# Three pieces of work around the fp16 projection: weights' low parts, subtractions of x, rotary tables

## The edit

It moves work within the streams of DVE and ACT and from one to the other; nothing is left out of the computation. In chunk 0 `low_w` goes from behind `gated(0, 4)` to behind `gated(0, 5)`, with the statistics of the blocks j = 4 and 5 behind it in one call. The second scaling of the rotary tables goes from DVE to ACT. In every chunk but the last, `low_x(c+1, 0)` goes from behind `gated(c, 2)` to the head of block 2, and `low_x(c+1, 1)` from behind `gated(c, 3)` to behind `gated(c, 4)`. On ACT, `copy_x(c+1, 1)` goes ahead of `high(c, 1)` and `silu(c, 2)` in chunks 1 to 6.

```diff
@@ ScalarE
+            def second_scale():
+
+                act.wait_ge(rope_read, CT)
+                for o in range(2):
+                    table = rope_sb[:, :, :, o, :]
+                    act.activation(table, table, ACT.Copy, scale=wunit[:, o:o + 1]).then_inc(rope_scaled, 1)
...
                 high(c, 0)
                 if more:
                     copy_x(c + 1, 0)
+                    if c:
+                        copy_x(c + 1, 1)
                 else:
                     rows(0, 0, 0, 4)
                 high(c, 1)
                 silu(c, 2)
-                if more:
-                    copy_x(c + 1, 1)
                 if c == 0:
+                    copy_x(1, 1)
                     high_w()
                 for j in range(3, KH):
                     silu(c, j)
                     high(c, j - 1)
+                if c == 0:
+                    second_scale()
                 high(c, KH - 1)
@@ VectorE
-            def second_scale():
-
-                dve.wait_ge(rope_read, CT)
-                dve.wait_ge(rope_scaled, 2)
-                dve.wait_ge(wunit_done, 1)
-                scale_rope(wunit)
...
                 for j in range(2, KH):
+                    if c + 1 < NCHUNK and j == 2:
+                        low_x(c + 1, 0)
                     if units:
                         n = units[j - 2]
                         maxima(0, n // 2, n % 2, LEAD_BANK)
-                    if c < 2:
+                    if c < 2 and (c or j < 4):
                         moments(2 * CT + 3 * (CT * c + j - 2), 3)
                     gated(c, j)
-                    if c + 1 < NCHUNK and j in (2, 3):
-                        low_x(c + 1, j - 2)
-                    if c == 0 and j == 4:
-                        low_w()
-                        second_scale()
+                    if c + 1 < NCHUNK and j == 4:
+                        low_x(c + 1, 1)
+                if c == 0:
+                    low_w()
+                    moments(2 * CT + 6, 6)
                 if c < 2:
                     inverse(c + 2, 2 * CT + 3 * CT * c, 2 * CT + 3 * CT * (c + 1))
```

## The computation

```python
xn = _layernorm(x, axis=-1)
# attention: 16 heads of 16; kv is both key and value
q, kv = split(xn @ Wq), split(xn @ Wkv)
q, kv = _apply_rotary(freqs, q) * SCALE, _apply_rotary(freqs, kv)
attn = softmax(einsum('bmd,bnd->bmn', q, kv))
a = merge(einsum('bij,bjd->bid', attn, kv)) @ Wout + bout
# feed-forward: int weights of 256 x 768, times 1/127
h = silu(einsum('bsd,hd->bsh', xn, wg)) * einsum('bsd,hd->bsh', xn, wu)
f = einsum('bsh,dh->bsd', h, wd)
return x + a + f
```

## Baseline

| | |
|---|---|
| time of the profiled execution | 875.66 us |
| its span in the trace | 873.9 us |
| PE busy over the span | 836.4 us (96%) |
| DVE busy | 762.1 us (87%) |
| ACT busy | 692.8 us (79%) |
| granted TensorE clock at 30 to 40 us | 0.92 |
| at 40 to 50 us | 0.74 |
| at 50 to 60 us | 1.00 |
| PE busy in 30 to 40 us | 6.22 us |
| DVE busy in 30 to 40 us | 9.80 us |

### Profiler output for the unedited kernel

The page is one execution under the profiler, slowest core; times in us unless marked ns, Lnnn a source line. Parts: engine busy times, 40 slices in busy tenths (PEclk is TensorE's granted clock), DMA queues, the critical chain, the costliest instruction groups (busy, mean ns, idle before and its releaser), DMA issues.

```text
span 873.9 us, 19473 instructions
## 1 busy us (share of the span) xinstructions
PE 836.4 (96%) x7488; PEld 326.0 (37%) x7488; DVE 762.1 (87%) x936; ACT 692.8 (79%) x1303; POOL 187.2 (21%) x411
## 2 busy tenths in 40 slices
PE   4898999999999999999999999999999999999998
PEld 2465555555433333333333333333333333333334
DVE  6897888788799999999999999999999999999902
ACT  4545445433799999999999999999999999999983
POOL 4523344435210000001111111111111111111210
PEclk9899999999999999999999999999999999999999
DMA  9112110011201111111112211111111221111222
GB/s 316 47 50 78 57 50 27 23 49 49 67 26 28 35 37 27 32 28 27 45 49 55 57 50 50 46 46 45 45 51 51 53 57 49 50 46 46 75 75 79
DMA packets 58498, 47.46 MB, mean 54 GB/s; under 512 B 18189, under 2 KB 48717, under 8 KB 58405
## 3 DMA queue, kind: packets, MB, share of 16 engines
q1 hardware_dynamic: 58404, 46.20, 18.1%
HBM read 28.57 MB, written 16.90 MB: 52 GB/s over the span
## 4 chain that ended last, share of the span: by engine, by line
PE 66%; ACT 24%; DVE 4%; issue 4%; POOL 0%; ACTq 0%; DVEq 0%
ACT arena L972 23%; PE ps L734 20%; PE ps L751 11%; PE ps L716 11%; PE ps L585 7%; PE ps L613 4%; PE ps L759 3%; PE ps L562 2%; PE ps L564 1%; PE ps L563 1%; PE ps L602 1%; PE ps L645 1%; DVE stats L1013 1%; DVE negmax L1137 1%; DVE side L1071 1%
## 5 line engine op out<-in xcount | busy, mean ns | idle before, releaser
L1137 DVE TENSOR_REDUCE negmax<-ps 128x2 f32<-128x1024 f32 x512 | 596.2, 1217 | 31.8 <-PE ps L751 27.7
L972 ACT ACTIVATE arena<-ps 128x512 f32<-128x512 f32 x1024 | 557.8, 595 | 49.4 <-PE ps L716 25.8
L734 PE MATMUL ps<-arena 128*32 128x256 f32 x4072 | 326.5, 392 | 2.2 <-issue 2.0
L716 PE MATMUL ps<-qs,ks 51*128 51x512 f16 x1024 | 198.2, 382 | 9.6 <-ACT arena L972 8.6
L751 PE MATMUL ps<-ks,qs 48*128 48x512 f16 x976 | 190.2, 386 | 0.0
L734 PEld LDWEIGHTS ps<-arena 128*32 128x32 f32 x4072 | 80.3, 107 | 122.6 <-issue 121.5
L751 PEld LDWEIGHTS ps<-ks,qs 48*128 48x128 f16 x976 | 46.7, 92 | 188.5 <-issue 183.2
L899 ACT ACTIVATE side<-ps 128x512 f32<-128x512 f32 x48 | 28.7, 597 | 94.8 <-PE ps L585 94.8
L585 PE MATMUL ps<-arena,side 128*128 128x512 f16 x384 | 89.0, 380 | 0.2
L716 PEld LDWEIGHTS ps<-qs,ks 51*128 51x128 f16 x1024 | 51.6, 93 | 91.5 <-ACT arena L972 53.8
L1299 POOL TENSOR_TENSOR mparts<-rowmax,munit 128x16 f16<-128x16 f32 x32 | 7.6, 238 | 291.8 <-DVE rowmax L1147 291.8
(11 more groups left out here) (101 smaller groups left out, 522.7 us busy)
## 6 DMA issues: line engine op xcount, KB each, us to landing
parts_d<-arena SPq DMA_DIRECT2D x64, 128.0 KB
x_all<-x_dram SPq DMA_DIRECT2D x8, 512.0 KB, 8.8
qs<-parts_d SPq DMA_DIRECT2D x64, 64.0 KB, 1.9
ks<-parts_d SPq DMA_DIRECT2D x64, 64.0 KB, 1.9
o_d<-arena SPq DMA_DIRECT2D x124, 32.0 KB
arena<-o_d SPq DMA_DIRECT2D x24, 128.0 KB
arena<-inv_d SPq DMA_DIRECT2D x48, 64.0 KB
out_dram<-arena SPq DMA_DIRECT2D x24, 128.0 KB, 1.8
```

The source lines that it names most:

```text
L716: mm = pe.matmul(ps[:, score_bank(place(p, kt, 2 * half + a)), :], ks[ring][top:top + ROWS, kt * P:(kt + 1) * P], qs[ring][top:top + ROWS, ...
L734: mm = pe.matmul(ps[32 * j:32 * j + 32, 7, cols], vstage[pl % 2][:, j % 2, kt, :], probs[PER_STEP * (kt % PBUF) + j][:, cols], start=(kt = ...
L972: act.activation(probs[PER_STEP * (kt % PBUF) + j], ps[:, score_bank(place(p, kt, j)), :], ACT.Exp).then_inc(exp_done, 1)
L1137: dve.tensor_reduce(negmax[pl % 2][:, h, :, kt], ps[:, bank:bank + 2, :], AX.X, ALU.max, negate=True).then_inc(max_done, 1)
```

## Measured

The edit hardly moved the run time (-0.47%).

The kernel after takes 872.13 us, the median of 8 runs (871.30 to 875.69); the kernel before takes 877.41 us beside it. The ratio is 0.9953, 95% interval 0.9939 to 0.9967. By the ratio that is 4.1 us gained, where 6.9 us had been summed. A second set of 12 runs gave 0.9950 (0.9932 to 0.9967). All ratios are taken from fast runs; one of ten runs of the kernel with the chunk 0 part alone took 927.36 us at a mean granted clock of 0.852, a slower state that the others don't show, and is left out of its ratio.

What follows compares the result with a forecast made beforehand. DVE was taken to bound the end of chunk 0 and chunk 1, with PE full in chunks 2 to 6. Gains of 4.4 + 2.5 = 6.9 us, carried through attention unchanged, gave 868.9 us, range 866.5 to 872.3.

Steps and rivals of the forecast that it cites:

- 4.4 us for chunks 0 and 1: Chunks 0 and 1: reciprocal from 42.12 to about 39.6, 2.5 us, plus about 1.9 us of DVE idle removed.
- the subtractions of x out of the maxima's way: Chunks 2 to 6: second maximum ends before its bank is wanted; 0.42 us PE wait, with small gaps 0.5 each, 2.5 total.
- the way to slower: Second x copy ahead of silu 2 delays gate blocks 1 us in six chunks, chunk 0's gain lost: about 879 us; slower 0.02.
- The last gated product of chunk 0 was to rise by 4 us: End of chunk 0: last gated product moves from 39.11 to 35, where gate and up block 5 bounds it.
- The table load was to hide under the statistics: Chunk 1's root on ACT: its 1.28 us table load doesn't wait for its operand, so it runs during the statistics.
- the low weights, 1.4: End of chunk 0 on DVE: low weights take 1.4 us, done by 36.7; projection starts about 3.2 us earlier.
- Further idle of about 1.9 us in chunk 1 goes: Chunk 1: DVE's idle of about 1.9 us waiting for PE vanishes, with PE ahead and the first subtraction first.
- Hardly any idle and no fall of the clock: Projection of chunk 1 on PE: starts about 3.2 us earlier, with hardly any idle and an expected unreduced clock.

Runs made afterwards that it cites:

- the chunk 0 part alone: Kernel before with only low weights and six statistics behind the last gated product and tables scaled by ScalarE; x subtractions and copies unmoved: 875.30 us, ratio 0.9985.
- both edits: Kernel after with GpSimd waiting for the low weights and, in chunk 2, gate and up blocks ahead of early score blocks: 868.52 us, ratio 0.9909.

## Review

### Why the prediction was right in direction and too high in gain

The forecast was 868.9 us, in a range of 866.5 to 872.3, from a sum of 6.9 us gained. The time was 872.13 us. It lies within the range, but the comparison is the ratio, 0.9953, or 4.1 us: about 0.6 of the sum. The forecast started from 875.57 us, and the kernel before measured 877.41 us beside the kernel after, so the time alone says little.

The account by stages, each taken from a profiled execution in which the clock stayed up in it: the forecast was 4.4 us for chunks 0 and 1 and 2.5 for the rest. The chunks 0 and 1 gave 1.16 + 1.32 = 2.5 us, and chunk 2 and those behind it 0.54 + 2.54 = 3.1: 5.6 us. The difference of 1.9 us in chunks 0 and 1 is mostly the low weights. That the ratios give 4.1 to 4.4 us and not 5.6 is put down here to executions in which the clock falls in chunk 2; this is argued and not shown, and the intervals are 1.2 us or more to either side.

**The main cause of the gain: the subtractions of x out of the maxima's way.** With the moved subtractions and copies of x alone the kernel had a ratio of 0.9960 to the kernel before. VectorE takes the second maximum before TensorE wants its bank back, and the wait of 0.42 us ahead of the third early score block is gone. From the turn of x for chunk 4 to the last down products it takes 112.20 us for 114.73, with the chunk 0 part in as well 112.19: 2.54 us in four chunks, or 0.63 each. The forecast said 0.5 a chunk, which was a little low. The loss that it named as the way to slower, a second copy of x in front of silu, costs nothing there. VectorE's wait for the first copy of x, which it named too, does cost: with these moves alone chunk 0 was 0.36 us longer, behind a wait of 0.64 us for that copy.

**The last gated product of chunk 0 was to rise by 4 us: right.** It started 8.65 us behind the first one, where it had been 12.75 us, and waited 0.66 us for the silu of gate and up block 5, as the forecast had it; ScalarE scaled the tables in 0.90 us and had room for it.

**The table load was to hide under the statistics: right.** It began at 38.03 us, right behind the last high part, and the root waited for VectorE; idle time ahead of the reciprocal went from 2.31 to 0.37 us. The Trainium skill, in "ScalarE: Activation LUTs", section "What ACT_TABLE_LOAD costs", gives about 1283 ns for the load itself; the trace agrees with 1.28 us.

**The step that failed first: "the low weights, 1.4", in the sum for chunk 0.** They took 2.94 us in their new place behind the last gated product. In their old place, GpSimd's low part began 0.8 us behind them and fell mostly on the table scaling that followed, and both paid for it (1.60 us for 1.16 on GpSimd, 1.51 for 0.60 on VectorE). So the 1.5 us that the forecast took out of VectorE's stream were 0.6 of scaling and 0.9 of GpSimd's doing, and GpSimd's share only moved to other instructions. With only the subtractions and copies of x moved it fell on the low weights: they took 2.31 us and the scaling 0.60, together the same 2.9. In their new place GpSimd was at its low parts of blocks 4 and 5 (2.73 us for 2.27), and the two engines held each other up. With GpSimd made to wait for the low weights they took 1.41 us again, and the kernel's ratio went from 0.9953 to 0.9937. The Trainium skill states this in "SBUF — State Buffer", section "Who interferes with whom": a VectorE instruction with two inputs in SBUF contends with a GpSimd instruction that reads SBUF. The trace agrees: the low weights read two SBUF tensors and doubled, while the statistics, which read one, kept 0.39 us each beside GpSimd's bias additions. So the projection of chunk 1 started 1.03 us earlier, counted from the first gated product, and not 3.2; the reciprocal came 0.74 us earlier and not 2.5. Chunk 0 gave 1.16 us, and the 0.42 above 0.74 was luck: the product of 12 columns behind the reciprocal no longer met GpSimd's bias additions (0.17 us for 0.71). The intervals of the two ratios overlap; it is the trace, 1.10 us less in chunk 0, that settles this term.

**"Further idle of about 1.9 us in chunk 1 goes": mis-sized.** It was to be VectorE's wait for TensorE, 1.86 us in the trace before. VectorE still waits 0.64 us for the first copy of x, now that the subtraction stands at the head of block 2. Chunk 1 became 1.32 us shorter.

**The step that was left out: chunk 2's wait for a DMA.** The first early score block needs stacked queries and keys, and TensorE had idled 1.40 us for them before the change too. The forecast took 0.5 us off chunk 2 like the others; with the clock up the chunk did get 0.54 us shorter (26.73 us for 27.27). But in the first profiled execution after, TensorE idled 2.93 us there, 1.4 of them because the DMA queue took 2.24 us for 0.89 over the last two stacks, its granted clock went to 0.50, two gate and up blocks took 3.60 and 2.70 us for 1.90 each, and the chunk took 31.07 us. That is 3.8 us more than before, and 4.3 of the 5.7 us by which this execution's span of 873.6 us exceeds that of another execution of the same kernel, 867.9; most of the rest, 1.8 us, lies ahead of the first gated product. With the gate blocks ahead of the score blocks in that one chunk, the kernel took 869.91 us, within 1.8 us over six runs, ratio 0.9928. With this and the GpSimd wait together it took 868.52 us, ratio 0.9909, or 8.0 us. That is more than the forecast sum of 6.9, since this order also removes idle time that the kernel before had and the forecast never counted: chunk 2 took 25.89 us, where with the GpSimd wait alone and the clock up it took 27.00. The 1.4 us by which the order brought the median down (871.33 to 869.91 us) are idle time and clock together; what the clock alone costs in the median isn't measured.

**"Hardly any idle and no fall of the clock" at the projection of chunk 1: half right.** The idle time was 2.26 us, of which the slow low weights were 1.5. The clock stayed up in one profiled execution after and fell in the other, at 0.35 us in chunk 1. Before, it had fallen there in the profiled execution (matmuls of 0.63 us), and VectorE set the pace of chunk 1. A fall in chunk 2, where TensorE is nearly full, costs directly: 4.3 us between the two executions, 1.4 of idle time and 2.9 of slower blocks. The Trainium skill, in "TensorE: Matmul & The Clock Gate", section "HAM oscillation — how this bites in real kernels", describes a kernel whose clock falls again and again behind waits for DMA. The trace agrees in that the fall comes behind such a wait; here it is one wait.

Left open is how often the clock falls in chunk 2: a profile shows one execution, and of the five profiled executions with a part or all of the change and the score blocks first in chunk 2, three had it. Of the kernel before there is one profile, without it; but its times spread as widely (6.0 us over 29 runs), so it may have the fall in other executions, and then the change did not bring it. What sets it off beyond the idle time isn't settled.

### What to carry to other kernels

An instruction's duration is read from where it stands, so when it moves, look at what GpSimd does at its new place: the low weights took twice their time beside it (2.94 us for 1.41), the statistics kept theirs (0.39 us). And look at what it does at the old place: the table scaling's 1.51 us were 0.6 of work, and the rest stayed behind when it moved. Count the longer time or order the two by a semaphore. When a stage is made earlier, look for the next wait on a DMA and what TensorE has to do meanwhile; put independent matmuls there first, as a short wait can cost as much in clock behind it as in idle time (blocks of 3.17 and 3.43 us for 1.90 behind waits of 1.55 and 1.19 us). And compare stages by differences within a trace: two executions of one kernel here differed by 5.7 us of span.

### What the runs showed of the hardware that was not expected

The same length of idle time ends in either state of the clock. Behind 1.19 and 1.55 us of idle time in chunk 2 the first block ran at half speed for most of its length (3.43 and 3.17 us); behind 1.40, 1.52 and 1.79 us it didn't (1.90 us). At the projection of chunk 1 one program idled 2.26 us with no fall and 2.25 us with one. So an idle gap of over a microsecond is a risk and not a fixed price, and it shows as spread: 6.5 us over twelve runs of the kernel after, 1.6 us over six with both edits; but the kernel with GpSimd's wait alone spread over 9.5 us in twelve (one of them, 877.68 us, at a mean granted clock of 0.949; the rest over 3.9), and the kernel before over 6.0 in 29.

GpSimd held a VectorE instruction of 12 columns for half a microsecond: 0.71 to 0.73 us beside the bias additions, 0.17 us without them.

A queue's issue can stall by itself: two stacking DMAs took 2.24 us to issue in one execution and 0.89 us in another of the same kernel, and TensorE's wait grew by the same 1.4 us.
